# A relational graph layer and a sixteen-expert layer on one core: messages from unsplit float32 sums, and routing tables prepared a turn early

**Profiler page.** The page is one execution under the profiler, slowest core; times in us unless marked ns, Lnnn a source line. Parts: engine busy times, 40 slices in busy tenths (PEclk is TensorE's granted clock), DMA queues, the critical chain, the costliest instruction groups (busy, mean ns, idle before and its releaser), DMA issues.

```text
span 1021.1 us, 19445 instructions
## 1 busy us (share of the span) xinstructions
PE 757.9 (74%) x4905; PEld 657.7 (64%) x4906; DVE 617.1 (60%) x1616; ACT 357.1 (35%) x425; POOL 686.0 (67%) x621
## 2 busy tenths in 40 slices
PE   0356887768888777887877875048999999899981
PEld 0233766657777666777666774037888888788871
DVE  6777667576666666765666666946444444334465
ACT  4713333453333344333344434032222222222323
POOL 1177777777777777777777730246577687868775
PEclk9765979788788878888788787568999999999995
DMA  8554444445444333433334320156645746557557
GB/s 215 156 178 136 140 139 136 136 144 153 147 130 128 100 100 101 124 102 99 103 99 127 98 62 26 37 169 204 210 144 182 240 146 214 159 203 201 163 150 219
DMA packets 93631, 146.00 MB, mean 143 GB/s; under 512 B 13367, under 2 KB 67595, under 8 KB 93610
## 3 DMA queue, kind: packets, MB, share of 16 engines
q0 software_dynamic: 25968, 70.94, 24.4%
q1 hardware_dynamic: 50144, 59.14, 18.0%
q10 hardware_dynamic: 17498, 15.68, 4.7%
HBM read 109.90 MB, written 33.98 MB: 141 GB/s over the span
## 4 chain that ended last, share of the span: by engine, by line
PE 42%; issue 16%; DVE 12%; DMA 12%; POOL 7%; ACT 5%; DVEq 4%; ACTq 1%; SPq 0%; POOLq 0%
PE ps L1405 15%; PE ps L1552 11%; PE ps L1534 7%; PE ps L1398 6%; POOL got L519 5%; DMA y_tab<-ffn 5%; ACT part L676 4%; DMA got<-x_tab,idx 4%; DVE part L994 2%; PE ps L1560 2%; DVEq L980 1%; DMA acc<-in_x 1%; DVE store L980 1%; DVE hot L962 1%; DVE stat L1021 1%
## 5 line engine op out<-in xcount | busy, mean ns | idle before, releaser
L519 POOL DMA_INDIRECT got<-x_tab,idx x425 | 423.3, 996 | 172.3 <-issue 155.3
L1398 PE MATMUL ps<-hot,got 125*128 125x256 f16 x1700 | 234.2, 298 | 122.8 <-DMA got<-x_tab,idx 111.9
L1398 PEld LDWEIGHTS ps<-hot,got 125*128 125x128 f16 x1700 | 171.6, 105 | 175.0 <-issue 114.4
L1552 PE MATMUL ps<-part,operands 128*128 x696 | 181.7, 411 | 4.1 <-POOL part L544 2.9
L1405 PE MATMUL ps<-part 128*128 128x256 f32 x1152 | 179.2, 327 | 1.6 <-DVE part L994 1.3
L1405 PEld LDWEIGHTS ps<-part 128*128 128x128 f32 x1152 | 175.4, 237 | 2.4 <-DVE part L994 2.3
L980 DVE TENSOR_TENSOR store<-store,ps 128x512 f32 x150 | 102.8, 685 | 100.8 <-PE ps L1398 92.1
L1552 PEld LDWEIGHTS ps<-part,operands 128*128 128x128 f32 x696 | 130.9, 195 | 31.8 <-issue 4.7
L994 DVE SCALAR_TENSOR_TENSOR part<-store,part 128x256 fp32r<-128x256 f32 x192 | 103.2, 615 | 64.8 <-ACT part L676 64.8
L962 DVE TENSOR_SCALAR hot<-key_row,pass,drel 125x256 f16<-125x256 f16 x425 | 126.5, 363 | 6.3 <-issue 5.8
L1534 PE MATMUL ps<-part,operands 128*128 x696 | 100.5, 295 | 17.7 <-DVE operands L1273 17.7
(11 more groups left out here) (221 smaller groups left out, 711.9 us busy)
## 6 DMA issues: line engine op xcount, KB each, us to landing
store<-in_L_ffn_w SPq DMA_DIRECT2D x48, 512.0 KB, 5.6
xs_tab<-x_sb SPq DMA_DIRECT2D x16, 512.0 KB, 3.4
y_tab<-ffn SPq DMA_DIRECT2D x9, 896.0 KB, 4.4
ffn<-xs_tab ACTq DMA_DIRECT2D x59, 128.0 KB, 2.4
y_tab<-ffn ACTq DMA_DIRECT2D x58, 128.0 KB
got<-x_tab,idx POOLq DMA_INDIRECT x425, 2.8
acc<-in_x SPq DMA_DIRECT2D x5, 560.0 KB
x_tab<-got SPq DMA_DIRECT2D x5, 560.0 KB
```

What stands on the lines that cost most here:

```text
L519: nc.gpsimd.indirect_dma_start(got[:, c, :], None, x_tab, bass.IndirectOffsetOnAxis(ap=idx[:, c:c + 1], axis=0)).then_inc(gathered[c], 16)
L1398: last = mm(ps[:, WIN_BANK[g], k * KEYS:(k + 1) * KEYS], got[0:CE, c, a * DIM + k * P:a * DIM + (k + 1) * P], hot[0:CE, g % HOT, c - c0, : ...
L1552: last = mm(ps[:, UP_BANK + w, :], xsT[:, a, k, :], part12[:, bass.ds(at + b, 1), w, k, :].rearrange("p a n -> p (a n)"), start=(k == 0 an ...
```

**Starting point.**

| what | value |
| --- | --- |
| time, median of 3 (lowest, highest) | 1023.98 us (1021.87, 1025.37) |
| the profiled execution | 1022.84 us, span 1021.1 us |
| 0 to 112 us, opening and first turns | PE busy 49.04, DVE 77.68, POOL 52.79 us; clock 0.76 |
| 112 to 300 us, turns | PE busy 143.75, DVE 125.69, POOL 144.12 us; clock 0.85 |
| 300 to 590 us, turns | PE busy 229.99, DVE 192.90, POOL 222.35 us; clock 0.82 |
| 625 to 680 us, routing | PE busy 14.39, DVE 42.16, POOL 11.00 us; clock 0.53 |
| 700 to 950 us, experts | PE busy 234.42, DVE 106.98, POOL 188.99 us; clock 0.98 |

**Computes.**

```python
def _L0_gnn_ref(node_repr, weight, bias, edge_index, edge_types):
    h_all = jnp.einsum('ni,roi->rno', node_repr, weight)      # 8 relations, 256 x 256
    msgs = h_all[edge_types, src]
    messages = jax.ops.segment_sum(msgs, dst, num_segments=3125)
    return messages + bias

def _L0_ffn_ref(x, gate_w, gate_b, w1, w2, w3):
    logits = jnp.einsum('bsd,de->bse', x, gate_w) + gate_b
    probs = jax.nn.softmax(logits, axis=-1)
    top_probs, top_idx = jax.lax.top_k(probs, 2)
    top_probs = top_probs / jnp.sum(top_probs, axis=-1, keepdims=True)
    ...                                                       # silu(x w1) * (x w2), then w3, of 512
x = x + _L0_gnn_ref(_layernorm(x), ...)                       # dst is sorted
x = x + _L0_ffn_ref(_layernorm(x)[None], ...)[0]
```

**Change tried.** The weights and the sums are kept whole in float32: the messages are 16 float32 products for a tile where there were 48 of split parts, and neither ScalarE nor VectorE writes parts of the sums. The buffer of sums is laid out relation by relation, so that TensorE reads it directly; the scale is taken out when the message is added. ScalarE moves the rest of the sums on without a wait for the low part. ScalarE clears the first buffer, where DMAs did. The choice of experts and the ranks of tiles 0 to 20 are made in the last two turns, on 16-bit one-hots and summed in PSUM. The slot table is found by a comparison of one code per pair with a code per slot, and one product per pair of tiles gives the token number. Experts 0 and 1 are always first, so that their weights are loaded without the order; positions and the order are computed behind the first rows' fetch.

```diff
@@ the messages
-            def message(bank, high, low, r, k):
-                for a, b in PARTS:
-                    last = mm(ps[:, bank, 0:DIM], (high, low)[a][:, k, r, :], wT[:, b, k, r * DIM:(r + 1) * DIM], ...)
-            def messages(n, halves=False):
-                    pe.wait_ge(tile_low, n + 2)
+            def messages(n, at, groups, bank=MSG_BANK):
+                pe.wait_ge(win_added, groups + NG)
                 pe.wait_ge(acc_added, n + 1)
                 for k in range(KT):
                     for r in range(RELS):
+                        last = mm(ps[:, bank, 0:DIM], sums[:, at, k, r, 0:P],
+                                  wT[:, k, r * DIM:(r + 1) * DIM],
+                                  start=(r == 0 and k == 0), stop=(r == RELS - 1 and k == KT - 1))
@@ ScalarE
-            def take_tile(v, groups):
-                nc.scalar.activation(tileT[:, 0, :, :, :], buffer(v, 0, P * RELS)..., ACT.Copy, scale=1.0 / SCALE)...
-            def shift(v):
-                act.wait_ge(tile_low, v + 1)
-                nc.scalar.copy(buffer(v + 1, 0, BK - TK), buffer(v, TK, BK)).then_inc(moved_on, 1)
+            def move_on(v, i, groups):
+                act.wait_ge(win_added, groups + NG)
+                act.wait_ge(tile_summed, v + 1)
+                nc.scalar.copy(buffer(i + 1, 0, SPAN - TP), buffer(i, TP, SPAN)).then_inc(moved_on, 1)
+            def clear_sums(v):
+                nc.scalar.copy(room[:, 0:KT * BK], zero[:, 0:1].to_broadcast([P, KT * BK])).then_inc(sums_clear, 1)
@@ VectorE, in every turn
-            def low_tile(n):
-                        last = v.scalar_tensor_tensor(out=tileT[:, 1, k, rels, :], in0=whole_sums[:, rels, :], scalar=1.0 / SCALE,
-                                                      in1=tileT[:, 0, k, rels, :].bitcast(F32), op0=ALU.mult, op1=ALU.subtract)
-                v.tensor_tensor(tile_at(acc, tile), tile_at(acc, tile), ps[0:TP, bank, 0:DIM], ALU.add)...
+                v.scalar_tensor_tensor(out=tile_at(acc, tile), in0=ps[0:TP, bank, 0:DIM], scalar=1.0 / SCALE, in1=tile_at(acc, tile), ...)
@@ VectorE, turns 23 and 24 and what follows
+                    if at == 0 and last:
+                        dve.wait_ge(ranks_begun, b * GEN_W + w + 1)
+                        lanes(0, FIRST_PART, then)
+                    elif at == 0 and then:
+                        choose(0, 0, FIRST_PART, then)
+                            choose(1, 0, FIRST_PART, then)
                     normalize2(n - 1, tile)
-                    choose(1, 0, TILES - 2, in_sweep(b * GEN_W + w, CHOICE_STEPS))
+                    low_hots(0, 4)
                     add_gate_bias(n - 1, tile)
+                    low_hots(4, 10)
+                    add_tile(n, tile_24, WIN_BANK[NG - 1])
+                    ...
+            def low_hots(t0, t1):
+                for t in range(t0, t1):
+                    for k in range(2):
+                        last = v.tensor_scalar(low_hot(k, t), lane_row[0:TP, :], low_f[:, k, t:t + 1], value[:, t:t + 1],
+                                               ALU.is_equal, ALU.mult)
             for k in range(2):
-                choose(k, TILES - 2, TILES, step)
+                choose(k, FIRST_PART, TILES, step)
@@ VectorE, the slots
-            v.tensor_tensor(slot_hot, bc(high_h...), bc(key_row[0:TP, 0:SLOT_TILES], PAIR, 1), ALU.is_equal).then_inc(high_ready, 1)
-            ...
-            for k in range(2):
-                v.tensor_tensor(low_hot[:, k * TILES:(k + 1) * TILES, :], bc(low_h[:, k, :], [TP, TILES, P], 2), ...)
-                if k == 0:
-                    v.tensor_scalar(high_hot[:, :, 1, :], slot_hot, lane[:, 0:1], None, ALU.mult).then_inc(inv_hots, 1)
+            lanes(FIRST_PART, TILES, step)
+            low_hots(16, 18)
+            dve.wait_ge(code_spread, 1)
+            step(v.tensor_copy(code_row[:, :], ps[0:TP, CODE_BANK, 0:SLOT_TILES]))
+            for k in range(2):
+                v.tensor_tensor(slot_hot[:, k * TILES:(k + 1) * TILES, :], bc(code[:, k, :], PAIR, 2),
+                                bc(code_row[:, :], PAIR, 1), ALU.is_equal).then_inc(inv_hots, 1)
+            low_hots(18, TILES).then_inc(inv_hots, 1)
+            v.tensor_scalar(token[:, 0:SLOT_TILES], ps[:, INV_BANK, 0:SLOT_TILES], float(MID_TOKEN), None, ALU.add).then_inc(token_done, 1)
@@ GpSimd
-            nc.gpsimd.tensor_tensor(high_hot[:, :, 0, :], slot_hot, bc(tile_1[:, :, :]...), ALU.mult).then_inc(tile_part, 1)
@@ TensorE, last turn
                     window(v0, t, 3)
+                    pe.wait_ge(choice_step, (b * GEN_W + w) * SWEEP_STEPS + 2 * CHOICE_STEPS)
+                    ranks(0, FIRST_PART).then_inc(ranks_begun, 1)
                     turn_x2(v0 + t - 2)
+                    messages(v0 + t - 1, 1, (v0 + t) * NG + HALF)
+                    gate_logits(v0 + t - 2)
                     window(v0, t, 4)
                     window(v0, t, 5)
-                    messages(v0 + t - 1, halves=True)
-                    last_messages(b * GEN_W + w)
                     turn_x2(v0 + t - 1)
+                    messages(v0 + t, 0, (v0 + t + 1) * NG, WIN_BANK[NG - 1])
@@ VectorE, first expert tile
             low_xs(0)
+            order_tables()
+            positions()
+            split_first(0, (DOWN_PART,))
             oct_tables()
             expert_tile(0, 0, first=True)
```

More of the change, by code:

```diff
@@ L500, in _ @@
             nc.gpsimd.memset(ones[:, :], 1.0).then_inc(pool_const, 1)
-            pool.wait_ge(pool_const, 2)
+            nc.gpsimd.memset(ones_h[:, :], 1.0).then_inc(pool_const, 1)
+            pool.wait_ge(pool_const, 3)
             nc.gpsimd.affine_select(out=ident[:, :], in_=ident[:, :], compare_op=ALU.not_equal, fill=1.0, base=0,
                                     pattern=[[-1, P]], channel_multiplier=1).then_inc(const_ready, 1)
-            nc.gpsimd.affine_select(out=before[:, :], in_=ones[:, :], compare_op=ALU.is_gt, fill=0.0, base=0,
+            nc.gpsimd.affine_select(out=before[:, :], in_=ones_h[:, :], compare_op=ALU.is_gt, fill=0.0, base=0,
                                     pattern=[[1, P]], channel_multiplier=-1).then_inc(const_ready, 1)
@@ L1017, in add_tile @@
                 dve.wait_ge(tile_summed, n + 2)
-                v.tensor_tensor(tile_at(acc, tile), tile_at(acc, tile), ps[0:TP, bank, 0:DIM], ALU.add).then_inc(acc_added, 1)
+                v.scalar_tensor_tensor(out=tile_at(acc, tile), in0=ps[0:TP, bank, 0:DIM], scalar=1.0 / SCALE, in1=tile_at(acc, tile),
+                                       op0=ALU.mult, op1=ALU.add).then_inc(acc_added, 1)
                 dve.wait_ge(acc_added, n + 2)
@@ L1065, in choose, with lanes @@
                     then(v.tensor_tensor(both, hot1[:, t0:t1, :], hot_k, ALU.add))
+            def lanes(t0, t1, then):
+                cols = slice(t0, t1)
+                table = late_at[:, 0:t1 - t0, :] if t0 else rank_at
+                for hot_k, of_pair in ((hot1, rest), (hot2, others)):
+                    then(v.tensor_tensor(of_pair[:, cols, :], hot_k[:, cols, :], table, ALU.mult))
+                for k, of_pair in enumerate((rest, others)):
+                    then(v.tensor_reduce(pos_f[:, k, cols], of_pair[:, cols, :], AX.X, ALU.add))
+                then(v.tensor_copy(pos[:, :, cols], pos_f[:, :, cols]))
+                then(v.tensor_scalar(high_i[:, :, cols], pos[:, :, cols], P.bit_length() - 1, None, ALU.logical_shift_right))
+                then(v.scalar_tensor_tensor(out=low_f[:, :, cols], in0=high_i[:, :, cols], scalar=float(-P), in1=pos_f[:, :, cols],
+                                            op0=ALU.mult, op1=ALU.add))
+                v.scalar_tensor_tensor(out=code[:, :, cols], in0=pick[:, :, cols], scalar=float(E_STEP), in1=high_i[:, :, cols],
+                                       op0=ALU.mult, op1=ALU.add)
+            def low_hots(t0, t1):
[3 more added lines that the diff above has]
+                                               ALU.is_equal, ALU.mult)
+                return last
             def add_bias(n):
@@ L1071, in add_bias, with turn @@
                                        in1=rows, op0=ALU.mult, op1=ALU.add).then_inc(bias_added, 1)
-            def turn(v0, i, b, w, parts=True, norm=True, last=False):
+            def turn(v0, i, b, w, parts=True, norm=True, last=False, then=None):
                 groups = [(i, g) for g in range(HALF, NG)] + ([] if last else [(i + 1, g) for g in range(HALF)])
@@ L1089, in turn @@
                         add_tile(n, node_tile(i - 1, b, single))
+                    if at == 0 and last:
+                        dve.wait_ge(ranks_begun, b * GEN_W + w + 1)
+                        dve.sem_inc(stats2_begun, 1)
+                        lanes(0, FIRST_PART, then)
+                    elif at == 0 and then:
+                        dve.wait_ge(tabs_zeroed, tab_stores * 16)
+                        choose(0, 0, FIRST_PART, then)
                     if at == 0 and parts:
[L1091 removed]
```

(98 more changed lines are left out.)

375 lines of the change are left out of this document (150 added, 225 removed).

**Effect.** Change in run time: -3.5%.

| what | before | after |
| --- | --- | --- |
| time, median of 4 | 1024.65 us | 985.77 us (983.67 to 995.36) |
| ratio, with its 95% interval | | 0.9654 (0.9597 to 0.9711), faster |
| the profiled execution | 1022.84 us, span 1021.1 us | 995.36 us, span 993.7 us |
| fetches of edge rows, first to last start | 551.6 us | 533.5 us |
| last such fetch to last logit | 34.1 us | 33.3 us |

The profiled execution of the changed kernel is the slowest of its four timed ones, about 10 us above their median (an execution outside the four took 993.81 us, another 987.62 us). A later profile of a variant that differs in one ScalarE copy only (last experiment) shows 29.4 us from the last fetch to the last logit and 326.1 us in the last row, with the other stretches within 1 us except the one that the copy sits in.

The account below looks back on a forecast made before the run. GpSimd's fetches, not TensorE, were taken to set the pace of the turns, with a serial path behind the last fetch. 1024 - 16 (turns) - 24 (serial path: 27 less 3 given back) = 984 us, range 966 to 1004.

Parts of the forecast that it names:

- GpSimd sets the pace of the turns: Turns: GpSimd's 425 fetches, not TensorE, set the pace; without VectorE's low-part writes 20 us less, minus 4.
- The 4 us taken off: Turns: 4 us subtracted from the 20 us fetch gain for what follows, TensorE needing 20.5 us of a 21.3 us turn.
- a float32 product at 0.6 us: TensorE's messages in the turns: 256 columns at clock 0.82 estimated at 0.6 us, or 9.6 us a tile.
- The last logit 9 us earlier: Behind the last fetch: without split parts and the queue of expert choice on VectorE, last logit about 9 us earlier.
- The tables: Behind the last logit: ranks, bases and positions shrink by about 4 us; slot product and low one-hots save about 14.
- Given back at the first experts: Before the first expert tile: order and positions now stand there and give back 3 us.

Follow-up runs that it names:

- last experiment: Changed kernel with ScalarE's 2.75 us copy of the second expert's weights back ahead of the first rows' copy, as before the change: 983.20 us (0.9593).

**Why the prediction came true, and where a step of it missed.**

The forecast was 984 us, with 966 to 1004 us as range, from 1024 us; measured were 985.77 us from 1024.65 us.

**The main cause.** Nearly all of the 38.9 us comes from two stretches. The fetches of the edge rows, issued by GpSimd, last about 533 us from first to last instead of 551.6 us, and the path from the last logit to the first fetch for the experts takes 20.7 us instead of 39.4 us. The first part has nothing to do with the float32 products: with VectorE's eight writes of low parts alone taken out of every turn of the kernel before, the fetches lasted 532.1 us and the kernel took 18.9 us less, and it was the issues that got shorter (403.4 us in all instead of 423.3 us), not the waits for their indices (17.2 and 16.8 us). Each of these writes reads two SBUF operands. All 57 issues over 1.15 us in the kernel before overlapped them, most of them 1.2 to 1.3 us long instead of 0.95 us. With nearly as much VectorE work with one SBUF operand put into the changed kernel the fetches stayed at 533.3 us; with writes of two SBUF operands put back it took 1049.53 us. Instructions that write 512 values per partition from one SBUF and one PSUM input lengthened no issue beyond 1.05 us.

The Trainium skill states a rule for it in "SBUF — State Buffer", under "SBUF: two separate sides": VectorE and GpSimd hold a shared port pair as an exclusive lock, also for a VectorE instruction with two SBUF inputs against a GpSimd instruction that reads SBUF. The traces agree as to who delays whom (in one turn three issues of 1.25 to 1.28 us under eight writes that take 0.6 us each). But an issue was also held for 4.62 us, far longer than any one write: with the writes put back, 18 issues ended only 0.77 us behind the last of the eight. There the measurement decides: what an issue can lose is a whole series of such writes, not one.

**GpSimd sets the pace of the turns: right.** The prediction counted 20 us for the long issues and took off 4 for TensorE, 16 in all; measured were 18 to 19 us. The 4 us taken off were the miss. The prediction had sized a float32 product at 0.6 us, 9.6 us a tile, from a product of 368 columns that took 1.6 us at a clock near 0.53. In proportion to columns and clock that row gives 0.7 us, which would not have fitted into the turn; so it was partly by luck that 0.6 us came nearer. The 400 products took 190.3 us, 0.48 us each and 7.6 us a tile, at granted clocks of 0.89 to 0.90 in the turns; at a clock of 1.00 they took 7.08 us a tile. The split messages had cost 7.5 us a tile, so TensorE's load did not grow. The Trainium skill counts four passes for a true float32 product ("FP8 and Floating Point Precision", under "TensorE Precision Notes"); each product is two instructions in the trace, and no run here separates the passes.

**The last logit 9 us earlier: this step missed.** It was forecast because the last message's addition had waited some 8 us for the choice of experts on VectorE. That wait shrank to 3.3 us, but the products did not come sooner: the ranks of 21 tiles and both messages run one after the other, and 12 one-hots of 2.8 us now stand ahead of the addition. Measured were 33.3 us from the start of the last fetch to the last logit in one profile and 29.4 us in another with the same order, against 34.1 us before: 1 to 5 us. The last message ended 25.4 and 21.4 us behind the last fetch in these two, and 21.2 us before. Putting the messages back to back, with tile 23's transposes behind them, changed nothing (985.51 us), so the place of the messages alone is not what holds the logit. That the one-hots hold it is read from two traces and was not tried.

**The tables: right in the sum, less so in its two parts.** The forecast took 18 us off the path behind the last logit (4 for the tables of ranks and positions, 14 for the slots); measured were 18.7 us. From the last logit to the comparison of the slots it is 12.3 us instead of 14.8 us, 2.5 us less, and from there to the first fetch for the experts 8.3 us instead of 24.6 us, 16.3 us less. With only tiles 0 to 4 prepared early this path took 12.0 us more and the kernel 997.16 us, so the early work of the changed kernel is needed for this gain. How the gain divides between work moved ahead and work dropped was not measured, since the kernel before also chose the experts of 23 tiles early.

**Given back at the first experts: right in kind, too small.** The forecast was 3 us, for order and positions. Measured were 5.2 us (27.8 us instead of 22.6 us to the first result). About 3 of them are one ScalarE copy of weights that waits, in queue order, behind the first stored rows: with it back in its place it was 24.7 us, and the kernel took 983.20 us. On the same chip a kernel with the copy where the change put it, and another order of TensorE's last turn, had 27.0 us and 985.51 us. The copy was not named in the prediction. The remaining 2 us may be the second fetch of first rows, whose issue took 2.47 us while VectorE wrote another part from two SBUF operands; that was not tried.

The terms together, with the better of the two readings at the logit: -18.8 (fetches) - 4.7 (to the logit) - 18.7 (to the experts) + 5.2 = -37 us, against -38.9 us of the medians. The forecast had -16, -9, -18 and +3, or -40 us. That its sum came so close is in part luck: 4.3 us too much at the logit and 2.2 us too little given back were partly made up by 2.8 us too little at the fetches and 0.7 us at the tables.

**What to carry to other kernels.**

Where GpSimd issues indirect DMAs without a pause, compare the median of an issue with the mean and look at what VectorE does during the long ones: here a series of instructions with two SBUF operands cost GpSimd 18 to 19 us, and taking them out helped although VectorE had time to spare. Size a TensorE instruction from rows at the clock of the stretch it will run in. And when an in-order queue gets a new wait, list what stands behind it: a 2.75 us copy that had been free became part of the path because it was put behind a wait for a DMA.

**What the runs showed of the hardware.**

- The cost of such an overlap is not fixed. Eight writes of two SBUF operands cost three issues 0.3 us each in one turn of the kernel before. Nearly the same writes, put into the changed kernel without the wait for ScalarE ahead of them, made 18 of 425 issues take more than 2 us, one of them 4.96 us.
- A delayed issue ends in step with the writes. In the kernel before, all 57 issues over 1.15 us ended 0.77 us behind the last of eight writes or a whole multiple of 0.525 us earlier, and 0.525 us is the distance from one write to the next.
- Single instructions of this kind cost little. In the last two turns of the changed kernel VectorE's choice of experts reads two SBUF operands in instructions of 0.51 us with pauses between them; six issues overlapped one or two of these, and the longest took 1.08 us. In the profile of the kernel with the weight copy back in its place one issue took 1.21 us there.
- It works the other way round too. In the timeline of the changed kernel a VectorE instruction over 25 values per partition, which took 0.17 us in the kernel before, lasts as long as the GpSimd instruction beside it:

```profile
671.31 4.50 POOL L546 TENSOR_TENSOR part<-store,part 128x2048 fp32r<-128x2048 f32 x1
671.48 4.37 DVE L1281 TENSOR_SCALAR wsum<-wts 125x25 f32<-125x25 f32 x1
```

- In the kernel before, a one-row comparison on VectorE lasted 5.54 us beside the GpSimd product of the same length (652.06 and 651.80 us), on the path to the first fetch for the experts. Two VectorE instructions over as many values took 0.41 us each right behind it. The change removed that product.
